# A graph-attention and mixture-of-experts kernel: routing work moved between steps and tiles

### What does this kernel compute?

```python
edge_index = jnp.stack([src, dst])
x = x + gnn(layernorm(x), edge_index, W, att_src, att_dst, bias)   # graph attention with self loops
x = x + ffn(layernorm(x)[None], ...)[0]

# gnn: e = leaky_relu(alpha_s[src] + alpha_d[dst]); alpha = softmax of e over the edges of one dst
#      out = segment_sum(h[src] * alpha, dst) + bias,   h = x @ W
# ffn:
rh = relu(features @ router_w1 + router_b1)
expert_logits = softmax(rh @ router_w2 + router_b2)
top_w, top_i = top_k(expert_logits, 2)
routing_weights = softmax(top_w)
h1 = relu(features @ expert_w1[e] + expert_b1[e])
h2 = relu(h1 @ expert_w2[e] + expert_b2[e])
expert_out = h2 @ expert_w3[e] + expert_b3[e]
combined = sum over the two choices of expert_out * routing_weights
```

### What does the change do?

- In the expert tiles, `meta_dve(k + 1)`, the reading of names and gates that frees a tile's buffer, comes ahead of the routing work of DVE's tile step and no longer behind it.
- ACT's exponential for the gates (`gate_act`) is issued in stage 8 and no longer in stage 9; DVE reads it in stage 9 as before.
- ACT normalises a block's seven rows as four in stage 2 and three in stage 3.
- In the routed steps, the scaling of the seven windows is spread over four steps where it took three, what follows comes one step later, the bias is added to the next block's x rows in steps 7 and 8 of the block ahead, and the three parts of the lists stand at steps 26, 28 and 29. The ranks and the exponential of block 2 then fall behind the loop.

```diff
-ROUTE_LAST = 26
+ROUTE_LAST = 29
...
-TURN_0 = 8
+TURN_0 = 9
...
-SCALED_AT = {1: (0, 1, 2), 2: (3, 4), 3: (5, 6)}
+SCALED_AT = {1: (0, 1), 2: (2, 3), 3: (4,), 4: (5, 6)}
...
             iterate(act, act_iter)
+            gate_act(ROUTED_FIRST - 1)
...
-            def norm_act(b):
-                act.wait_ge(p3_rstd, 2 * b + 2)
-                if uses_of(yn_of(b), b) > 1:
-                    act.wait_ge(scattered[yn_of(b)], (uses_of(yn_of(b), b) - 1) * (32 * BW))
-                for t in range(BW):
+            def norm_act(b, windows):
+                if windows[0] == 0:
+                    act.wait_ge(p3_rstd, 2 * b + 2)
+                    if uses_of(yn_of(b), b) > 1:
+                        act.wait_ge(scattered[yn_of(b)], (uses_of(yn_of(b), b) - 1) * (32 * BW))
+                for t in windows:
                     normal_row(b, t, yn_row(b, t)).then_inc(p3_yn, 1)
...
-                    if s == 2:
-                        norm_act(b)
+                    if s in (2, 3):
+                        norm_act(b, range(0, 4) if s == 2 else range(4, BW))
                     if s == 7:
                         softmax_act(b)
-                    if s == 9:
+                    if s == 8:
                         gate_act(b)
...
             iterate(pe, pe_iter)
+            rank_beside(ROUTED_FIRST - 1, turned(STEPS + 2))
...
+            def bias_x(b, part):
+                t0, t1 = ((0, 4), (4, BW))[part]
+                if part == 0:
+                    dve.wait_ge(x_in[0], 32 * (X_BEFORE + b + 1))
+                dve.tensor_tensor(x3[:, t0:t1, :], x3[:, t0:t1, :], gbias[:, :].unsqueeze(1).to_broadcast([P, t1 - t0, DIM]),
+                                  ALU.add).then_inc(x_added, 1)
+
             def route_dve(k):
-                x3 = xrow.rearrange("p (t d) -> p t d", d=DIM)
+                if k in (UNROLL + 2, UNROLL + 3):
+                    bias_x(0, k - UNROLL - 2)
...
+                    if o in (7, 8) and b + 1 < ROUTED_FIRST:
+                        bias_x(b + 1, o - 7)
...
-                    if o >= 24:
+                    if o in (26, 28, 29):
                         for i in lists_after(b):
-                            lists_dve(i, o - 24)
+                            lists_dve(i, (26, 28, 29).index(o))
...
-                if k == 0:
-                    meta_dve(1)
+                if 1 <= k + 1 < NT:
+                    meta_dve(k + 1)
...
-                if 2 <= k + 1 < NT:
-                    meta_dve(k + 1)
                 if 0 <= k - 1:
                     j = k - 1
                     dve.wait_ge(o_ps, j + 1)
```

More of the change, by code:

```diff
@@ L987, in route_act @@
                         last.then_inc(r_scaled, 1)
-                    if o == 5:
+                    if o == 6:
                         std_act(b)
@@ L997, in route_act @@
                         normal_row(b, t, yn_row(b, t) if b == 0 else ywin[t % 2]).then_inc(p3_yn, 1)
-                    if o == 18:
+                    if o == 19:
                         softmax_act(b)
-                    if o == 21:
+                    if o == 22:
                         gate_act(b)
@@ L1200, in _, with rank_beside @@
             pe.wait_ge(windows_in, 16)
+            def rank_beside(b, turns):
+                pe.wait_ge(both_set, b + 1)
+                if turns:
+                    pe.wait_ge(r_set, turns)
+                pe.matmul(bank[1][:, 428:470], later, both, start=True, stop=True)
+                pe.matmul(bank[1][:, 470:512], ones3, both, start=True, stop=True).then_inc(rank_ps, 1)
             def route_pe(k):
                 for b, o in routed_at(k):
[L1204 to L1209, removed]
+                    if o == 22:
+                        rank_beside(b, turned(k))
                 for b, o in routed_at(k):
@@ L1692, in lists_dve @@
                 dve.tensor_copy(start_list[:, t0:t0 + nt], at[:, 1, :]).then_inc(lists_set, 1)
+            x3 = xrow.rearrange("p (t d) -> p t d", d=DIM)
+            def bias_x(b, part):
[4 more added lines that the diff above has]
+                                  ALU.add).then_inc(x_added, 1)
             def route_dve(k):
-                x3 = xrow.rearrange("p (t d) -> p t d", d=DIM)
+                if k in (UNROLL + 2, UNROLL + 3):
+                    bias_x(0, k - UNROLL - 2)
                 for b, o in routed_at(k):
@@ L1719, in route_dve @@
                         dve.bn_stats(stats3[:, t * 6:(t + 1) * 6], token_row(n)).then_inc(p3_stats, 1)
-                    if o == 4:
+                    if o == 5:
                         aggr_dve(b)
-                    if o == 6:
+                    if o == 7:
                         rstd_dve(b)
-                    if o == 17:
+                    if o == 18:
                         dve.wait_ge(p3_lg_ps, b + 1)
@@ L1730, in route_dve @@
                         dve.tensor_tensor(C[0], C[2], wide(0), ALU.subtract).then_inc(p3_ex_in, 1)
-                    if o in (19, 20):
-                        top_dve(b, o - 19)
-                    if o == 22:
+                    if o in (20, 21):
+                        top_dve(b, o - 20)
+                    if o == 23:
                         gates_dve(b)
-                    if o == 23:
+                    if o == 24:
                         dve.wait_ge(r_set, turned(k))
                         place_dve(b, bank[1][:, 428:512])
-                    if o >= 24:
+                    if o in (26, 28, 29):
                         for i in lists_after(b):
-                            lists_dve(i, o - 24)
+                            lists_dve(i, (26, 28, 29).index(o))
             wreg, ahead = {}, {}
```

### What does the profiler show before the change?

One profiled execution on the slowest core, in us unless ns is written; L12 is line 12 of the kernel. 1 busy time (PEld: TensorE's weight loads), 2 busy tenths in 40 slices (PEclk: granted clock), 3 DMA queues, 4 the chain that ended last, 5 costly groups with the idle time before them and its releaser, 6 DMA issues. The chain is left out here.

```text
span 2673.9 us, 63571 instructions
## 1 busy us (share of the span) xinstructions
PE 2081.6 (78%) x16766; PEld 1599.2 (60%) x16767; DVE 1715.4 (64%) x5628; ACT 1044.5 (39%) x3237; POOL 1787.5 (67%) x1823
## 2 busy tenths in 40 slices
PE   5557777778787887888888888887888867777786
PEld 4435555556555665666666666665666656566675
DVE  5545556566666676776777777778888865454332
ACT  3522233233333333333343434444555444443343
POOL 1167777777777777777777777777765654555654
PEclk9768788888888889899998999999998978888898
DMA  4574444444343344344444444343433364344444
GB/s 157 178 179 110 109 108 109 108 108 109 108 108 109 108 108 109 108 109 109 108 109 109 108 109 109 108 109 108 120 109 86 90 213 102 76 94 96 100 89 59
DMA packets 163839, 297.98 MB, mean 111 GB/s; under 512 B 40896, under 2 KB 102558, under 8 KB 163680
## 3 DMA queue, kind: packets, MB, share of 16 engines
q0 software_dynamic: 96384, 238.69, 35.4%
q1 hardware_dynamic: 53760, 52.01, 6.5%
q10 hardware_dynamic: 13568, 5.85, 0.8%
HBM read 250.47 MB, written 47.53 MB: 111 GB/s over the span
## 5 line engine op out<-in xcount | busy, mean ns | idle before, releaser
L804 POOL DMA_INDIRECT arena<-node_rows,column_data x1568 | 1489.8, 950 | 546.6 <-issue 474.2
L1248 PE MATMUL bank<-arena 128*128 128x260 f32 x3904 | 1076.9, 424 | 21.7 <-DVE arena L1809 21.7
L1248 PEld LDWEIGHTS bank<-arena 128*128 128x128 f32 x3904 | 794.2, 213 | 220.8 <-DVE arena L1809 71.2
L1809 DVE SCALAR_TENSOR_TENSOR arena<-bank,arena 128x512 f32<-128x512 f32 x976 | 665.7, 685 | 0.0
L1776 DVE TENSOR_TENSOR_SCAN scan_ring<-flag_ring,bank 32x128 f32<-32x128 f32 x244 | 99.3, 407 | 441.8 <-PE bank L1299 424.2
L1764 DVE TENSOR_TENSOR arena<-bank,col_ring 128x512 f32<-128x512 f32 x488 | 326.0, 668 | 17.1 <-ACT col_ring L926 17.1
L1035 ACT ACTIVATE arena<-bank 128x1024 bf16<-128x1024 bf16 x244 | 249.8, 1024 | 218.6 <-PE bank L1273 218.6
L1028 ACT ACTIVATE acc<-acc,keep x976 | 260.6, 338 | 176.4 <-DVE acc L1850 104.8
L836 POOL DMA_INDIRECT out_dram<-arena x108 | 173.9, 1610 | 196.7 <-DVE arena L1969 133.7
L939 ACT ACTIVATE score_ring<-arena 128x32 f32 x244 | 63.0, 258 | 568.6 <-SPq L664 466.7
L1273 PE MATMUL bank<-ident_b,arena 128*128 128x128 bf16 x1952 | 210.9, 237 | 83.9 <-DVE arena L1764 80.0
(11 more groups left out here) (279 smaller groups left out, 2108.0 us busy)
## 6 DMA issues: line engine op xcount, KB each, us to landing
arena<-node_rows,column_data POOLq DMA_INDIRECT x1568
arena<-slot_rows SPq DMA_DIRECT2D x54, 260.0 KB, 3.0
node_rows<-acc SPq DMA_DIRECT2D x7, 910.0 KB, 10.5
arena<-in_x SPq DMA_DIRECT2D x7, 768.0 KB, 4.9
out_dram<-acc SPq DMA_DIRECT2D x7, 768.0 KB
ew<-in_L_ffn_expert_w SPq DMA_DIRECT2D x18, 256.0 KB
flag_rows<-ew SPq DMA_DIRECT2D x8, 512.0 KB, 7.9
flag_ring<-flag_rows ACTq DMA_DIRECT2D x244, 16.0 KB
```

The costliest lines, as they stand in the source:

```text
L804: pool.indirect_dma_start(raw(g % SLOTS)[:, j * ROW:(j + 1) * ROW], None, node_rows, bass.IndirectOffsetOnAxis(ap=idx_tab[:, g * TILES + j ...
L1248: last = pe.matmul(bank[6 + v % 2][:, 0:ROW], onehot32(v)[:, j * P:(j + 1) * P], weighted(v)[:, j * ROW:(j + 1) * ROW], start=(j == 0), st ...
L1809: dve.scalar_tensor_tensor(parts[:, q, 0:HEAD_DIM], weight[:, q, :].to_broadcast([P, 2 * HEADS, HEAD_DIM]), CAP, rows[:, q, 0:HEAD_DIM], A ...
```

### How long did it take before?

| | us |
|---|---|
| median of 3 runs (lowest, highest) | 2673.22 (2672.11, 2681.32) |
| profiled execution: its own time | 2675.71 |
| profiled execution: span of the profile | 2673.9 |
| busy over the span: PE, DVE, ACT, POOL | 2081.6, 1715.4, 1044.5, 1787.5 |
| DVE busy in 2000 to 2100 us, the end of the routed steps | 86.20 of 100 |
| DVE busy in 2300 to 2350 us, in the expert tiles | 27.85 of 50 |
| POOL busy in 2300 to 2350 us | 25.89 of 50 |
| granted PE clock over the span, share of full speed | 0.888 |

### What was predicted before the run?

The prediction took a ring of DVE, loads, PE and ACT to bound the expert tiles' routing blocks, and POOL's adds the last tiles. It summed 2673 - 44 + 1 = 2630 us, range 2606 to 2654.

### Faster or slower?

The edit saved 1.6% of the run time.

The changed kernel took 2631.51 us (median of 4 runs, 2630.82 to 2637.27) where the kernel before took 2674.09 us beside it. The ratio is 0.9841, with a 95% interval of 0.9817 to 0.9864: 1.6% faster, 42.6 us by the medians.

A forecast was written before the change was run, and what follows sets the result against it.

The forecast's parts named there:

- 11 us net in each of four blocks: Expert tiles: up to 19 us a block gained, some 8 us returned, leaving 11 us, and 44 us over four blocks.
- Two terms that were added: Expert tiles: load about 9 us earlier in the worst step, plus the 9.9 us exponential stall removed; up to 19 us a block.
- the earlier load: Expert tiles: reading names ahead of DVE's top-two work starts the next tile's load about 9 us earlier in the worst step.
- the stall for the exponential: Expert tiles: DVE stands 9.93 us for ACT's gate exponential, 37.4 us over four blocks; issuing it a tile earlier removes this.
- 8 us a block: Expert tiles: the estimated part of the up to 19 us a block that comes back.
- three reasons: Expert tiles: DVE's heavy steps do not shrink, its next product needs PE and ACT, POOL must scatter before a stage's first load.
- 84.3 us that PE waited: Expert tiles: PE's total wait for loads that themselves wait for DVE to read the next tile's names.
- POOL's pace: Last tiles: they run at POOL's adds, 6.36 us from tile to tile, and stay as they are.
- plus 1 us: Routed steps: work is spread, not reduced; plus 1 us net for ranks and exponential falling behind the loop.
- The forecast's way to no gain: POOL's adds and scatters already pace every block and earlier bias stalls DVE; near 2680 us; chance of within 0.5% 0.08.
- the stall of DVE for freshly loaded x rows: Routed steps: the earlier bias makes DVE wait for x rows loaded one step before; part of the way to near 2680 us.
- one ring: Expert tiles: late names delay the load, PE and ACT's exponential, for which DVE stands; up to 19 us a block to gain.

### Why was the prediction right?

**The main cause.** The time fell by 42.6 us, to 2631.51, because the next tile's names are now read ahead of DVE's routing work. That reading frees the tile's buffer; behind about 9 us of top-two work and statistics it held back the load, the load held back PE, and PE's step held back ACT. With this reorder alone the kernel took 2636.76 us, 35.7 less than the kernel before; PE's wait for loaded tiles fell from 90.7 to 59.0 us. With the exponential a tile forward alone it took 2651.63 us, 20.8 less. With both it took 2630.44, which is the whole gain: behind the reorder the exponential adds 6.3 us. The chain that ended last shows the whole way in the kernel before (start, length, what):

```profile
2313.15 2.61 DMA arena<-slot_rows
2315.80 1.11 PE bank L1383 x4
2316.91 4.59 PE bank L1360 x16
...
2323.34 1.28 ACT L961
...
2328.97 2.63 DMA arena<-slot_rows
2331.64 1.12 PE bank L1383 x4
```

DVE reads names at 2312.24, the load follows at 2313.15, PE starts on the tile at 2315.80, and ACT comes to the exponential (L961) only behind PE's products. DVE waits for it until 2324.88, reads the next names at 2328.03, and the next load starts late again, at 2328.97.

**The sum.** The forecast was 2630 us, by 11 us net in each of four blocks. The expert phase, from the first weighed result of an expert tile to the end, fell from 469.8 to 428.3 us, 41.5 in all, or 10.4 a block: both the place and the size were right.

**Two terms that were added are in part one.** The forecast took about 9 us a block for the earlier load and 9.9 for the stall for the exponential, up to 19 together. The stall was mostly a late load seen from farther down: ACT issued the exponential behind products of the same tile step, and these waited for the tile. With the names first and the exponential left in place, DVE's four stalls for the exponential fell from 37.4 us to 11.1. The two parts alone gain 56.5 us and together 42.0, so 14.5 us, or 3.6 a block, were counted twice. The forecast let 8 us a block return and took that from no row; 9 + 9.9 less the measured 10.5 (42.0 over four blocks) is 8.4. That the size came out is in part luck, since the overlap is not among the reasons that it gave.

**What came back.** For the 8 us a block the forecast named three reasons: DVE's own work, the product that DVE then waits for, and POOL's scatter ahead of a stage's first load. DVE's step with the top-two work and the statistics did stay as it was, 11.9 us before and 11.7 after. The scatter is a wait that really ends last: in one block, the step behind the former stall grew from 11.0 to 14.1 us, and PE stood idle 11.0 us for a load that could not start until a block's last rows had landed. In the kernel before, PE stood 8.4 us at the same tile, but for the late names. With the scatters issued in five tiles in place of seven, the changed kernel's time fell further, to 2614.26 us (62.7 less than the kernel before beside it), and PE's wait for loaded tiles from 56.9 to 29.6 us. Part of the wait for the scatter was there before the change as well (8.9 and 8.3 us at the last two openings of a stage, the first tile behind a newly routed block), so not all of it is gain handed back, and the forecast was wrong to put all of the 84.3 us that PE waited down to late names.

**What stayed as it was.** The last 12 tiles, which the forecast left at POOL's pace, took 65.9 us from result to result before and 66.3 after. The routed steps, forecast at plus 1 us, took 2673.14 us with their change alone against 2672.42: no difference. The forecast's way to no gain, POOL's order setting the pace of every block, holds only at the openings of stages; the stall of DVE for freshly loaded x rows cost nothing that can be measured. Splitting the normalisation was not run by itself; the full change and its two main parts have ratios to the kernel before of 0.9841 and 0.9838, so nothing that can be measured is left for it.

### What carries over to other kernels?

When an engine works through one ordered stream, look in its step for the short instruction that frees a buffer or starts a transfer and put it ahead of the long work that nobody else waits for in that step; here that was 35.7 us for moving under 1 us of work. Two stalls on one ring, a chain of waits that closes on itself, must not be added up: try each repair alone, since the farther stall may only echo the nearer one. And after a repair read the waits afresh, for the next limit (here an order of scatters on another engine, which held two openings of a stage before the change and five after it) shows its size only then and may be as cheap to move.

### What did the runs show of the hardware?

Three rows of ACT's timeline of the kernel before, at the end of DVE's 9.9 us stall for the exponential:

```profile
2322.42 0.90 ACT L1097 ACTIVATE arena<-eb,arena 128x256 f32 x2
2323.34 1.28 ACT L961 ACT_TABLE_LOAD   x1
2324.63 0.21 ACT L961 ACTIVATE rt<-rt 128x7 f32<-128x7 f32 x1
```

A table load of 1.28 us stood in the stall, ahead of an exponential of 0.21. The changed kernel has as many loads, 16, but the one for the exponentials now comes with the softmax two stages earlier (2282.01 us), and DVE's first instruction that needs the result has no idle time ahead of it. The Trainium skill, "ScalarE: Activation LUTs", section "What ACT_TABLE_LOAD costs", gives about 1283 ns for a load, and the trace agrees (1283 ns, the mean of each group); by the same section a drain makes a switch about 2.66 us in all, and this trace does not show that: from the end of the instruction ahead to the start of the exponential, 2324.63 - 2323.32 = 1.31 us pass.

Here a wait of PE cost a little more than its length. In the changed kernel PE worked at a granted clock of 1.00 in 2290.2 to 2296.1 us and then stood 11.0 us; behind that wait the clock was 0.50 of full speed, the 1.2 GHz level, in 2307 to 2309 us, and 1.00, 2.4 GHz, in 2315 to 2318.9; four transposes took 1.12 us in the first step and 0.60 in the second, and the sixteen products behind them 4.56 us and 3.62. That is about 1.5 us on top of the wait. Over the expert phase the mean granted clock rose from 0.87 to 0.91, and PE's busy time for the same instructions fell from 352.2 to 338.0 us, while PE's waits for loads fell from 90.7 to 56.9; no run shows by itself that the one comes of the other.
